# Similarities of three token tiles made during attention and kept in DRAM, in a fused attention and expert kernel

### What does this kernel compute?

```python
# x, ctx: (4, 512, 256) f32; 16 heads of 16; layernorm without scale
x = x + xattn(layernorm(x), ctx, ctx)          # cross-attention, Wq Wk Wv Wo and biases
x = x + ffn(layernorm(x))
def ffn(x):                                    # 2048 tokens, 8 heads, 64 keys of 128, top 16
    x_norm = x * rsqrt(mean(x*x) + EPS) * norm_w
    q = (x_norm @ wq).reshape(B, T, 8, 2, 128)
    sim = einsum('bthpd,hkpd->pbthk', q, keys)
    s1, i1 = top_k(sim[0], 16); s2, i2 = top_k(sim[1], 16)
    final_scores, pk = top_k(s1[..., :, None] + s2[..., None, :], 16)   # of the 256 sums
    idx = take(i1[..., :, None] * 64 + i2[..., None, :], pk)            # of 4096 experts
    hidden = gelu(einsum('btd,bthkd->bthk', x_norm, expert_down[idx])) * relu(final_scores)
    return einsum('bthk,bthkd->btd', hidden, expert_up[idx])
```

### What does the change do?

Tiles 4, 5 and 6 get their similarities as events of the thirteenth to fifteenth attention slot, in the same two banks as the other events. ScalarE copies each half to a small buffer, and a DMA puts it into `sim_d` in DRAM. Tile 4's are loaded to `sim` right after attention, those of 5 and 6 when the tile before is at its first `choose`. Tiles 7 to 15 have theirs as before. In the last stages the experts' numbers of a tile (GpSimd, `expert_numbers`) are asked for in the step of the first `choose`, no longer one step after it.

```diff
@@ -79,6 +79,7 @@
         downT_d = nc.dram_tensor("downT_d", (P, KD, JL, P), F32, kind="Internal").ap()
+        sim_d = nc.dram_tensor("sim_d", (3, P, HP * NK), F32, kind="Internal").ap()
         tok_d = nc.dram_tensor("tok_d", (TILES * P, 5 * P), BF16, kind="Internal").ap()
@@ -160,6 +161,8 @@
         st6e = mem.take(CH * 6).rearrange("p (t c) -> p t c", t=CH)
+        xs_early = mem.take(KD * P).rearrange("p (k t) -> p k t", k=KD)
+        sim_early = mem.take(512)
         mve = [mem.take(CH * 2).rearrange("p (t c) -> p t c", t=CH) for _ in range(2)]
@@ -190,6 +193,8 @@
         LAST = NA - 1
+        EARLY = ((12, 9, 13), (13, 12, 15), (14, 10, 15))
+        NS = NA + len(EARLY)
         TASKS = ([("search", h) for h in range(FH)] +  [("choose", s) for s in range(4)] +
@@ -234,6 +239,9 @@
                         ev.append((at + 5, "tok", tile - 1))
+            for tile, (slot, *at) in enumerate(EARLY, NA):
+                if g == slot:
+                    ev += [(at[n], "early", (tile, n)) for n in range(2)]
             if g < JL // 2:
@@ -241,7 +249,6 @@
                (4, "yT", (B - 1, 0)), (5, "yT", (B - 1, 1)), (6, "tok", LAST)]
-        SIM_AT = (2, 4)
         CLOCK_UP = 34
@@ -351,13 +361,15 @@
             else:
-                eng.wait_ge(sim_mm, tile * 2 - (2 * NA - 2))
+                eng.wait_ge(sim_mm, 2 * (tile - NS) + 2)
 
         def sim_taken(eng, tile, n):
-            if isinstance(tile, int) and tile < NA:
+            if tile < NA:
                 wait_taken(eng, "sim", (tile, n))
+            elif tile < NS:
+                eng.wait_ge(sim_ld, 16 * (tile - NA + 1))
             else:
-                eng.wait_ge(sim_ev, tile * 2 - (2 * NA - 1 - n))
+                eng.wait_ge(sim_ev, 2 * (tile - NS) + n + 1)
@@ -431,12 +443,14 @@
                        "fetch": [tile + 1 for s, tile, kind, i in tasks
-                                 if s == x and (kind, i) == ("search", 4) and tile + 1 < TILES],
+                                 if s == x and (kind, i) == ("search", 4) and NS <= tile + 1 < TILES],
+                       "bring": [tile + 1 for s, tile, kind, i in tasks
+                                 if s == x and (kind, i) == ("choose", 0) and tile + 1 < NS],
                        "mult": [(tile + 1, x - s) for s, tile, kind, i in tasks
-                                if x - s in (0, 1) and (kind, i) == ("extract", 0) and tile + 1 < TILES],
+                                if x - s in (0, 1) and (kind, i) == ("extract", 0) and NS <= tile + 1 < TILES],
                        "sums": [(tile, 2 * i // FH) for s, tile, kind, i in tasks
                                 if kind == "search" and (s + 1, i) in ((x, FH // 2 - 1), (x + 1, FH - 1))],
-                       "numbers": [tile for s, tile, kind, i in tasks if s + 1 == x and (kind, i) == ("choose", 0)],
+                       "numbers": [tile for s, tile, kind, i in tasks if s == x and (kind, i) == ("choose", 0)],
                        "turn": [tile for s, tile, kind, i in tasks if s + 3 == x and (kind, i) == ("extract", 3)]}
@@ -533,9 +547,29 @@
 
-                if not isinstance(tile, int) or tile > 0:
-                    sim_filled(sp, tile - 1)
+                if tile:
+                    sim_filled(sp, LAST if tile == NS else tile - 1)
                 sp.dma_start(xs, xn_d[:, :, bass.ds(tile * P, P)]).then_inc(xs_ld, 16)
+
+            def load_early_input(i):
+
+                sp.wait_ge(xn_wr[0], 16 * ((NA + i) // TB + 1))
+                sp.wait_ge(xn_wr[1], 16 * ((NA + i) // TB + 1))
+                if i:
+                    wait_filled(sp, "early", (NA + i - 1, 1))
+                sp.dma_start(xs_early, xn_d[:, :, (NA + i) * P:(NA + i + 1) * P]).then_inc(early_ld, 16)
+
+            def store_early(i):
+
+                for n in range(2):
+                    wait_taken(sp, "early", (NA + i, n))
+                    sp.dma_start(sim_d[i, :, n * 512:(n + 1) * 512], sim_early).then_inc(early_wr, 16)
+
+            def load_early(tile):
+
+                sp.wait_ge(early_wr, 32 * len(EARLY))
+                sp.wait_ge(st1, FH * tile)
+                sp.dma_start(sim, sim_d[tile - NA]).then_inc(sim_ld, 16)
@@ -600,6 +634,12 @@
                         store_choice(tile - 1)
+                for i, (slot, *_) in enumerate(EARLY):
+                    if g == slot:
+                        store_early(i)
+                for i, (slot, *_) in enumerate(EARLY):
+                    if g == slot - 1:
+                        load_early_input(i)
             def load_choice(tile, r):
@@ -624,7 +664,7 @@
             load_choice(1, 1)
-            load_sim_input(NA)
+            load_early(NA)
             load_down(0)
@@ -661,6 +701,8 @@
                         store_choice(tile)
+                    for tile in now["bring"]:
+                        load_early(tile)
                     for tile in now["fetch"]:
@@ -955,6 +997,10 @@
                     nc.scalar.copy(sim[:, n * 512:(n + 1) * 512], ps[:, :]).then_inc(done, 1)
+                elif name == "early":
+                    tile, n = index
+                    at_least(act, early_wr, 16 * (2 * (tile - NA) + n))
+                    nc.scalar.copy(sim_early, ps[:, :]).then_inc(done, 1)
                 elif name == "tok":
@@ -1016,7 +1062,7 @@
 
-                act.wait_ge(sim_mm, tile * 2 - (2 * NA - 1 - n))
+                act.wait_ge(sim_mm, 2 * (tile - NS) + n + 1)
                 if n == 0:
@@ -1053,8 +1099,6 @@
                     take(name, index)
-                if q - 1 in SIM_AT:
-                    take_sim(NA, SIM_AT.index(q - 1))
@@ -1529,6 +1573,11 @@
                         last = mm(ps[:, :], xs[:, k, :], wqk[:, k, n * 512:(n + 1) * 512], k == 0, k == KD - 1)
+                elif name == "early":
+                    tile, n = index
+                    pe.wait_ge(early_ld, 16 * (tile - NA + 1))
+                    for k in range(KD):
+                        last = mm(ps[:, :], xs_early[:, k, :], wqk[:, k, n * 512:(n + 1) * 512], k == 0, k == KD - 1)
                 elif name == "tok":
@@ -1598,10 +1647,9 @@
                 if n == 0:
-                    pe.wait_ge(xs_ld, tile * 16 + 16)
-                    if tile > NA:
-                        pe.wait_ge(key, tile)
-                at_least(pe, sim_ev, tile * 2 + (n - 2 * NA))
+                    pe.wait_ge(xs_ld, 16 * (tile - NS + NA + 1))
+                    pe.wait_ge(key, tile)
+                at_least(pe, sim_ev, 2 * (tile - NS) + n)
                 for k in range(KD):
@@ -1674,8 +1722,6 @@
                     event(name, index)
-                if q in SIM_AT:
-                    similarities(NA, SIM_AT.index(q))
```

More of the change, by code:

```diff
@@ L305, in build @@
         xs_ld = sem("xs_ld")
+        early_ld = sem("early_ld")
+        early_wr = sem("early_wr")
+        sim_ld = sem("sim_ld")
         xm_ld = [sem(f"xm_ld{i}") for i in range(2)]
```

### Where does the old version spend its time?

How to read it: one execution, slowest core, us unless ns; L and a number is a source line. 1 busy time by engine, 2 the same in 40 slices (tenths; PEclk the granted TensorE clock), 3 DMA queues, 4 the chain that set the end, 5 groups by cost and what they waited for, 6 DMA issues and landing times.

```text
span 1087.4 us, 27540 instructions
## 1 busy us (share of the span) xinstructions
PE 1002.3 (92%) x10114; PEld 718.4 (66%) x10114; DVE 883.9 (81%) x4242; ACT 393.4 (36%) x739; POOL 628.8 (58%) x790
## 2 busy tenths in 40 slices
PE   6899999988788866899999999999999999999998
PEld 4434344333223235788888888888888888888887
DVE  3776577999999997999989999999999899943211
ACT  2266665545555632222322222222222222232211
POOL 5430520541123238788768878887887787877411
PEclk9799999989989997799999999999999999999999
DMA  5844234223121136100001000000000100110000
GB/s 164 206 134 151 93 101 156 70 93 95 55 84 38 35 115 250 48 7 23 23 17 29 17 24 28 12 29 16 30 24 2 39 29 2 34 33 2 2 20 10
DMA packets 59798, 63.52 MB, mean 58 GB/s; under 512 B 7152, under 2 KB 56048, under 8 KB 59152
## 3 DMA queue, kind: packets, MB, share of 16 engines
q1 hardware_dynamic: 57744, 60.19, 17.7%
q10 hardware_dynamic: 1920, 1.57, 0.7%
HBM read 42.21 MB, written 19.53 MB: 57 GB/s over the span
## 4 chain that ended last, share of the span: by engine, by line
PE 75%; DVE 15%; issue 3%; DMA 2%; ACT 2%; POOL 2%; SPq 1%; ACTq 0%; DVEq 0%; POOLq 0%
PE bank L1428 72%; DVE mem L1331 5%; PE bank L1431 3%; DVE mem L1382 1%; DMA parts_d<-mem 1%; DVE mem L1179 1%; DVE mem L1178 1%; ACT mem L982 1%; DVE mem L1240 1%; DMA mem<-in_x 1%; DVE mem L1175 1%; DVE mem L1183 1%; DVE mem L1187 0%; POOL mem L763 0%; DVE mem L1154 0%
## 5 line engine op out<-in xcount | busy, mean ns | idle before, releaser
L1428 PE MATMUL bank<-mem 128*128 128x32 bf16 (+4 forms) x9634 | 958.5, 270 | 61.9 <-DVE mem L1331 20.5
L1428 PEld LDWEIGHTS bank<-mem 128*128 128x128 bf16 (+3 forms) x9634 | 669.6, 122 | 306.4 <-issue 106.2
L855 POOL TENSOR_TENSOR mem<-mem 128x1536 bf16<-128x1536 bf16 x121 | 333.7, 2763 | 73.7 <-PE bank L1428 38.7
L1331 DVE TENSOR_REDUCE mem<-bank 128x1 f32<-128x512 f32 x256 | 166.2, 684 | 60.8 <-PE bank L1428 60.3
L982 ACT ACTIVATE mem<-bank 128x512 f32<-128x512 f32 x256 | 147.6, 604 | 137.4 <-PE bank L1428 136.3
L1382 DVE TENSOR_TENSOR mem<-mem,bank 128x2048 bf16<-128x2048 bf16 x128 | 155.2, 1213 | 48.1 <-PE bank L1428 47.4
L1045 ACT COPY mem<-bank 128x512 f32<-128x512 f32 x128 | 75.1, 587 | 103.2 <-PE bank L1428 103.2
L862 POOL TENSOR_TENSOR mem<-mem 128x512 f32<-128x512 f32 x64 | 81.6, 1275 | 49.5 <-ACT mem L1034 49.5
L1034 ACT ACTIVATE mem<-bank 128x512 f32<-128x512 f32 x64 | 38.4, 599 | 157.5 <-PE bank L1428 157.5
L715 POOL TENSOR_TENSOR mem<-mem 128x32 f32<-128x32 f32 (+5 forms) x224 | 45.8, 242 | 80.7 <-DVE mem L1187 80.7
L1036 ACT ACTIVATE bank<-bank 128x512 f32<-128x512 f32 x64 | 37.2, 582 | 150.1 <-PE bank L1428 150.1
(11 more groups left out here) (109 smaller groups left out, 706.4 us busy)
## 6 DMA issues: line engine op xcount, KB each, us to landing
mem<-parts_d SPq DMA_DIRECT2D x168, 64.0 KB, 2.3
parts_d<-mem SPq DMA_DIRECT2D x16, 384.0 KB, 3.5
mem<-in_L_ffn_expert_down SPq DMA_DIRECT2D x16, 256.0 KB, 3.3
downT_d<-mem SPq DMA_DIRECT2D x16, 256.0 KB, 3.1
mem<-downT_d SPq DMA_DIRECT2D x4, 1024.0 KB, 7.2
mem<-in_L_ffn_expert_up SPq DMA_DIRECT2D x4, 1024.0 KB, 12.0
tok_d<-mem SPq DMA_DIRECT2D x16, 160.0 KB, 1.8
mem<-tok_d SPq DMA_DIRECT2D x16, 160.0 KB, 2.6
```

The costliest lines, as they stand in the source:

```text
L855: nc.gpsimd.tensor_tensor(ow[q % 2], i0, i1, ALU.mult).then_inc(ow_rdy, 1)
L1331: nc.vector.tensor_reduce(nmx[g % 2][:, i % TB, i // TB:i // TB + 1], psum[n % 3][:, :], AX.X, ALU.max, negate=True).then_inc(s_max, 1)
L1428: return nc.tensor.matmul(o, l, r, start=first, stop=last)
```

### How long did it take before?

| | |
|---|---|
| time, median of 3 runs | 1086.68 us (1085.79 to 1089.24) |
| profiled execution: own time, span | 1089.16 us, 1087.4 us |
| busy: PE, DVE, POOL, ACT | 1002.3, 883.9, 628.8, 393.4 us |
| chain that ended last, by engine | PE 75%, DVE 15%, issue 3%, DMA 2%, ACT 2%, POOL 2% |
| granted clock of TensorE, mean | 0.97 |
| DVE waits for experts' numbers (L1219 for L728), 450 to 960 us | 10.5 us in 6 waits, longest 4.2 us |

### Did it help?

The edit hardly moved the run time (-0.42%).

The changed kernel takes 1082.37 us (median of 10 runs, 1079.96 to 1085.50) against 1087.48 us (1084.76 to 1089.79) for the kernel before (10 runs): ratio 0.9958, 95% interval 0.9947 to 0.9970. That is 5.1 us less by the medians and 4.6 us by the ratio (3.3 to 5.8). Its profiled execution took 1081.11 us, with a span of 1079.3 us.

A forecast was written before the change was run, and what follows sets the result against it. VectorE was taken to set the pace in the late attention slots, TensorE after 460 us. 1086.7 + 3 (slots) - 2 (transition) - 6 (expert stage) = 1081.7 us, range 1077 to 1089.

The forecast's parts named there:

- The slots: Late attention slots: three tiles' similarities, 11.3 us, go into TensorE's 11.6 us of gaps; VectorE waits about 1 us per slot: +3 us.
- The transition: Between attention and expert stage: the fifth tile's second half, 2.45 us on the chain ahead of 48 coefficient matmuls, goes: -2 us.
- The expert stage: After 460 us: two tiles, 7.5 us, leave the limiting TensorE; VectorE's 8.2 us of room is spread over 140 us: -6 us.
- The sooner numbers: Expert stage: up to 10.5 us of VectorE's waits go, but TensorE hardly idles; they only help the -6 us come through.
- The slower case: Slots 13 to 15: gaps unfillable, most of 11.3 us appears; expert stage gains only 3 us: about 1091 us; slower given 0.15.

### Why the prediction came true, and which of its terms did not

**The cause.** The gain comes from the expert stage, where TensorE sets the pace: it is 7.6 us shorter in the profile. Two tiles' similarities no longer lie there (records of 512 columns 88 to 72), which gives 5.6 us. Another 1.85 us are a wait that is gone: TensorE stood idle for 1.86 us before the similarities of tile 8, until VectorE had made the keys of tile 7 at 598.54 us, and the sooner experts' numbers bring those keys forward. With the numbers sooner and the similarities as before that stretch of TensorE was 2.1 us shorter. The three tiles cost the attention slots about 2.5 us: put on top of the kernel before, unused, they made it 1089.83 us, ratio 1.0023. 7.6 less about 2.5 is 5.1, as the medians have it (4.6 by the ratio).

But the relief comes through only with the second half of the change. With the similarities early and the experts' numbers asked for as before the kernel took 1088.13 us, ratio 0.9999 (0.9986 to 1.0012); with the sooner numbers alone 1086.42 us, ratio 0.9991 (0.9978 to 1.0004); with both 1082.37 us, ratio 0.9958 (0.9947 to 0.9970). The two ratios alone multiply to 0.9990; the other 0.3%, some 3.5 us, exist only when both are there. By the three intervals this 3.5 us is an estimate good to about 2.4 us either way.

**How the two depend on each other.** The similarities of a tile wait for the keys of the tile before, these for the experts' numbers, and GpSimd made the numbers behind the next step's weighing (2.75 and 1.24 us). In the kernel before, the keys of tile 6 ended at 554.07 us and TensorE, without a gap from 545.45 to 577.49 us, came to them 0.86 us later. With the similarities early and the numbers late TensorE came sooner and stood still for 2.77 us until the keys were made at 555.5 us. It had a granted clock of 0.66 from 555 to 560 us. By the next tile's transposes it had lost 4.7 of the 5.1 us that it had gained. With both, GpSimd has the numbers done at 542.87 us, VectorE starts the keys at 545.12 us without a wait and ends them at 547.40 us, and TensorE comes to them at 548.72 us and goes on.

The Trainium skill, "Perfetto Trace Analysis", section "Optimization Strategy", advises to look for the gaps of the engine that should be full, to find the semaphore behind each and to make that dependency start sooner. The trace of the kernel before agrees: its one gap of over 1 us from 470 to 960 us, 1.86 us long, ends 0.10 us after the keys that TensorE waited for, and asking for the numbers sooner removes it. The wait of 2.77 us on the same dependency showed only once the load was off.

**The slots, foreseen +3 us: the size is right, the way is not shown.** TensorE had 11.6 us of gaps for 11.3 us of work from 290 to 350 us, and VectorE, the limit there, was expected to wait about 1 us per slot. Timed alone it is +2.5 us (1.0 to 4.0), in the profile of the change +2.2 us. But of these 2.2 us only 0.3 fall before the first maximum of the sixteenth slot, and VectorE's waits for TensorE from the thirteenth slot to the first one-hot are 2.6 us before, 3.8 us after and 2.5 us in the kernel with the early events on top. So a wait of 1 us in each slot is not what the profiles show.

**The transition, foreseen -2 us: wrong, 0.1 us longer.** The second half of tile 4's similarities stood with 2.45 us on the chain of waits, and that was read as time to be had. But the coefficient matmuls behind it also wait for GpSimd's weighing of their block. In the kernel before that weighing ended at 413.29 us, the very moment at which the similarities ended, and the matmuls started at 413.39 us. With the similarities gone it ends at 412.71 us and the matmuls start at 412.81 us, at the same distance from the first one-hot as before (22.6 us). With tile 4 alone made early the wait was 2.54 us, ended 0.10 us after the weighing too, and the transition was 0.2 us longer. The prediction saw that VectorE and GpSimd were close behind, and yet took only 0.45 us off; GpSimd was not behind but level.

**The expert stage, foreseen -6 us: right in kind, -7.6 us.** The prediction counted 7.5 us for the two tiles and took 1.5 us off for VectorE's lack of room. The tiles gave 5.6 us, a little less than the 6 foreseen. One part of the shortfall is the count itself: the 3.8 us of a tile are busy times that run into the next matmul, while its 512-column records start 0.43 us apart, eight of them 3.4 us. The rest is not traced to a cause, so whether VectorE's room is what limited it stays open; VectorE's busy time from 460 to 600 us rose from 131.8 to 138.5 us, nearly all that there is. The other 1.85 us are the wait for the keys of tile 7, which the prediction put at nothing.

**The sooner numbers, foreseen as help only: under-rated.** The prediction said that they only help the -6 us to come through, as TensorE hardly idles. They are what it hangs on: without them the change is worth nothing (ratio 0.9999). They also end a wait that TensorE had already, the 1.86 us. Alone they bring about 1.0 us by the ratio, with an interval that includes zero, and 1.5 us in the profile.

**The slower case,** most of 11.3 us added to the slots and 3 us of gain, about 1091 us, is excluded on its first half by the 2.5 us (at most 4.0) measured alone.

The total, 1081.7 us foreseen and 1082.4 us measured, is so close partly by luck, because errors cancel: 2.1 us too much gain in the transition, 1.6 us too little in the expert stage, 0.5 us too much cost in the slots.

### What carries over to other kernels?

When work is taken off the engine that sets the pace, list what that engine waits for next and when it becomes ready. A dependency that is ready just before the engine arrives (0.86 us here) leaves no gap in the profile before and takes the gain away afterwards. Two changes that each measure as nothing can be worth 0.4% together, so try the pair before dropping either.

An item on the chain of waits is worth only its distance to the next engine's finish: 2.45 us on the chain gave nothing, because GpSimd's weighing ended at the same moment. The engine that a profile names for a wait can be the wrong one. Look for the one that ended just before the wait did: here GpSimd, 0.10 us before, and not VectorE, 0.99 us before.

### What did the runs show of the hardware?

A wait of TensorE can cost more than its length. After standing still for 2.77 us in the kernel with the similarities early and the numbers late, it had a granted clock of 0.66 from 555 to 560 us, and 0.50, the lower of its two levels (1.2 GHz of 2.4), from 557 to 559 us. TensorE lost 4.7 us over that stretch, the wait and 1.9 us more. The 8 records of tile 7's similarities there, and then in the kernel after, at a granted clock of 1.00 (groups by form: busy us, mean ns, idle time before):

```profile
L1472 PE MATMUL bank<-mem 128*128 128x512 f32 x8 | 5.2, 791 | 2.8 <-DVE mem L1269 2.8
```

```profile
L1472 PE MATMUL bank<-mem 128*128 128x512 f32 x8 | 3.8, 592 | 0.0
```

After a gap of 1.49 us in the kernel with tile 4 alone made early the clock was 0.83 from 460 to 470 us. But it does not fall after every such gap: behind the 1.86 us gap of the kernel before it stayed at 1.00 up to 605 us and beyond. What makes the difference no run here shows. The Trainium skill, "TensorE: Matmul & The Clock Gate", section "What's actually happening", says that the throttled state is the default and that activity releases it; the trace agrees in that 0.50 followed a wait of 2.77 us and 1.00 was back from 560 to 570 us, with TensorE busy throughout.

The clock can also fall with no loss of time. Busy time by stretch in the transition, before and then after:

```profile
405.00:420.00 15.00, 9.49 (x209) 7.45 (x209) 11.86 (x21) 5.06 (x11) 12.61 (x15) 0.77 0.17 56
420.00:430.00 10.00, 5.51 (x192) 5.29 (x192) 6.91 (x19) 2.35 (x4) 8.31 (x4) 0.66 0.99 387
```

```profile
405.00:420.00 15.00, 7.71 (x206) 6.92 (x207) 11.90 (x18) 4.68 (x10) 12.68 (x14) 0.60 0.17 55
420.00:430.00 10.00, 5.70 (x197) 5.46 (x198) 6.90 (x22) 2.34 (x4) 8.08 (x3) 0.51 0.99 389
```

With less to do, TensorE was granted 0.60 for 0.77 and 0.51 for 0.66, and the stage kept its length, as VectorE and GpSimd set it.
